# Rows 2 and 3 share one group in the last path of a fused token, attention and mixture kernel

## The chip, the cores and the metric

The kernel runs on all 8 cores of one Trainium2 chip. Every core gets 4 of 32 images and texts and runs the same program on them; the cores don't talk to each other. The metric is the time on the device in microseconds (us), of the slowest of the eight cores. A core has five engines that run their own instruction streams and wait for each other on semaphores: TensorE (PE: matmuls into the 8 banks of PSUM), VectorE (DVE), ScalarE (ACT), GpSimd (POOL) and SyncE (SP, which here only issues transfers).

## What is computed

Each image is cut into 4 overlapping patches, which a matrix and a GELU turn into 4 tokens of 64 numbers; with 128 text tokens that is a sequence of 132 rows of 64. One attention layer follows, and then the layer that the change is in, a mixture of attention experts with a small feed-forward part:

```python
sx = einsum('bsh,ndh->bnsd', x, hl_w) + hl_b            # 4 heads of 16
att = softmax(scores + causal)                          # 4 experts per head
out = where(pad, 0, att @ v)
gs = softmax(out @ gate_w + gate_b)                     # weight of each expert
mixed = sum_e out_e * gs_e
hn = layernorm(mixed + resid)                           # over 16, per head
hx = where(fx == 0, 0, relu(fx @ fc1_w.T + fc1_b))
hx = layernorm(where(fx == 0, 0, hx @ fc2_w.T + fc2_b) + fx)
return hx * softmax(hx @ fgate_w.T)                     # a gate per head
```

The result is added to the layer's input h.

## The kernel before

The sequence of a row of the batch is split into 128 main positions and 4 tail positions. A core has 4 rows (0 to 3), and so 5 tiles for the last path: one of 128 positions for each row, and one (TAIL_TILE) with the 16 tail positions of all four.

The program has three parts. The **opening** makes the tokens and runs the first attention, in two halves of four sequences. The **middle** splits queries and keys into three bf16 parts (ACT `high` and `mid`, DVE `take_rest` and `low`), sends them into stacks by DMA, and then runs the four rows: `pass1` finds each query's largest score (DVE `row_max` reads it off PSUM), `send_maxima` writes it into the stack by a DMA of GpSimd, `pass2` makes scores less maximum, ACT `exp_main` takes the exponential, PE `weigh_b` sums the values, DVE `mask_out` masks them, PE `turn_out` turns them, and ACT `tile_out` puts them into o_tiles. `weigh_b(3)` is L1793 in the kernel before.

The **last path** runs on groups of tiles, C_TILES. In the kernel before there are four groups: row 0, row 1 with the tail tile, row 2, row 3. A group g goes through these steps, the first number in brackets being the line: DVE `c_gates1` (L1287 to L1297), ACT `c_gexp`, DVE `c_mix` (L1306 to L1320), ACT `c_square1`, DVE `c_var1`, GpSimd `c_deviation1` (L608, a power of -1/2), DVE `c_norm1`, PE `c_turn1` (L1858), ACT `c_fxT` (L882), PE `c_first` (L1867), DVE `c_hidden` (L1346), PE `c_second` (L1876), DVE `c_masked` (L1352), PE `c_center2` (L1899), ACT `c_square2`, DVE `c_var2` (L1358), GpSimd `c_deviation2` (L608), DVE `c_head_gates` (L1370 to L1377) and GpSimd `c_affine`, ACT `c_hexp` (L896), DVE `c_result` (L1386 to L1396), and SP `send_out`.

Nothing schedules this at run time. C_PLAN holds a point for each step and group; each engine walks the points in rising order (`run_steps`), first inside the rows (`token_part`) and then for the rest, and executes its own steps in that order. An instruction that waits holds up all that stand behind it on its engine. The order inside the opening and the rows is written out by hand.

TensorE also runs matmuls on a tile named idle whose results nobody reads (`keep_warm`, L1503): WARM, FILL1 and C_WARM say how many stand where. Each is 128x512 in bf16.

Of the kernel before, what the change touches and what calls it, by code (L numbers as in the profile page):

```python
# [25 lines left out]
NH, NE, HD = 4, 4, 16  # L26
# [11 lines left out]
TILES = B + 1  # L38
# [36 lines left out]
C_TILES = ((0, 1), (1, 3), (3, 4), (4, 5))  # L75
# [4 lines left out]
C_BANKS = (5, 6, 0, 1)  # L80
LAST_BANKS = (4, 1)
C2_BANKS = (5, 3, 7, 5)
# [4 lines left out]
    "gates": (11.976, 15.994, 17.41, 18.103),  # L87
    "gexp": (13.967, 16.0, 17.383, 20.963),
    "mix": (15.97, 17.41, 18.027, 20.96),
    "square1": (15.976, 19.07, 20.924, 21.086),  # L90
    "var1": (15.97, 17.437, 20.924, 21.143),
    "deviation1": (16.03, 20.71, 20.964, 26.26),
    "norm1": (17.407, 18.063, 21.083, 26.197),
    "turn1": (19.07, 20.961, 24.111, 26.915),
    "fxT": (19.133, 18.03, 24.09, 27.127),
    "nonzero": (19.103, 20.927, 21.209, 26.23),
    "first": (19.103, 21.179, 26.263, 27.693),
    "hidden": (18.06, 21.086, 26.194, 26.939),
    "second": (20.68, 24.114, 26.933, 27.696),
    "masked": (18.106, 24.117, 26.227, 27.005),  # L100
    "center2": (24.147, 26.909, 27.66, 28.736),
    "square2": (24.126, 26.82, 27.663, 28.773),
    "var2": (24.144, 26.23, 26.936, 28.767),
    "deviation2": (26.82, 26.883, 26.945, 27.63),
    "head_gates": (26.2, 26.96, 27.157, 28.797),
    "affine": (26.88, 26.972, 27.603, 27.669),
    "hexp": (26.96, 28.767, 28.797, 28.803),
    "result": (26.883, 27.633, 28.773, 28.797),
    "send": (24.126, 26.942, 26.191, 28.8)}

C_WARM = {('turn1', 0): 3, ('turn1', 1): 8, ('second', 2): 2}
# [89 lines left out]
def fusion_kernel(nc, x, txt, tokw, ca, c128, c64, fc, masks, out):  # L201
    ctx = ExitStack()
    with ctx:
# [330 lines left out]
        def _(sp):  # L534
# [45 lines left out]
            sp.wait_ge(s_c_out, 16 * (CGROUPS + 1))  # L580

        @block.gpsimd
        def _(pool):
# [83 lines left out]
            send_keys(0)  # L667
            gather4(1)
            send_keys(1)
# [6 lines left out]
            send_maxima(1)  # L676
            rs2(1)
            rs_tok2(1)
# [5 lines left out]
        def _(act):  # L684
# [107 lines left out]
            probs_turned4(0)  # L792
            tok_probs(0)
            probs_turned(0)
            tok_turned(0)
            square2(0)
            tok_square2(0)
            v_out(1)
            turned2(0)
# [109 lines left out]
            def row1():  # L909

                tail_probs(0)
                tail_queries(1)
                exp_main(0, 0)
                exp_main(0, 1)
                m_out(1)
                exp_main(0, 2)
                tok_square2(1)
                square2(1)
                exp_tail(1)
                exp_main(0, 3)  # L920
                tail_queries(2)

            def row2():

                tail_probs(1)
                exp_main(1, 0)
                turned2(1)
                exp_tail(2)
                exp_main(1, 1)
# [4 lines left out]
                tail_queries(3)  # L934
                exp_main(1, 3)
                tile_out(0)

            def row3():

                exp_tail(3)  # L940
                exp_main(2, 0)
                tail_probs(3)
                exp_main(2, 1)
# [6 lines left out]
                token_part(14)  # L950
                token_part(12)
                token_part(15)

            def last_row():

                exp_main(3, 0)
                token_part(16)
                exp_main(3, 1)
                exp_main(3, 2)
                exp_main(3, 3)  # L960
                tile_out(ROW_TILES[2])
                token_part(19)
                token_part(17)
                tile_out(ROW_TILES[3])
                token_part(18)
# [6 lines left out]
            split(0)  # L972
            exps(1)
            split(1)
            split(2)
            values_out()
            probs_turned4(1)
            probs_turned(1)
# [11 lines left out]
        def _(dve):  # L990
# [186 lines left out]
            tok_keys()  # L1177
            variance1(1)
            tok_queries()
# [16 lines left out]
            tok_center2(0)  # L1196
            residual_weights()
            tok_variance2(0)
            ffn_tables()
            norm2(0)  # L1200
            tok_norm2(0)
# [97 lines left out]
            def c_mix(g):  # L1299
# [19 lines left out]
                dve.wait_ge(s_resid, 1)  # L1319
# [84 lines left out]
            def row0():  # L1404

                row_max(0, 0)
                row_max(0, 1)
                row_max(0, 2)
                split_max(0)
                tail_max(0)  # L1410
                add_h1(1)

            def row1():

                row_max(1, 0)
                row_max(1, 1)
                mask_tail(0)
                row_max(1, 2)
                split_max(1)
                tok_h1(1)  # L1420
                tok_center2(1)
                center2(1)
                tail_max(1)
                variance2(1)
                tok_variance2(1)

            def row2():

                row_max(2, 0)
                norm2(1)  # L1430
                row_max(2, 1)
                mask_tail(1)
                tok_norm2(1)
                mask_out(0)
                row_max(2, 2)
                tail_max(2)
                tail_residuals()
                split_max(2)
                token_part(11)
                token_part(10)  # L1440
                mask_tail(2)

            def row3():

                row_max(3, 0)
                tail_max(3)
                mask_out(1)
                row_max(3, 1)
                row_max(3, 2)
                residuals()  # L1450
                split_max(3)
                mask_tail(3)
                token_part(15)
                token_part(12)
                token_part(13)
                token_part(14)

            def last_row():

                mask_out(2)  # L1460
                token_part(17)
                mask_out(3)
                token_part(16)
                token_part(19)
                token_part(18)
# [33 lines left out]
        def _(pe):  # L1499
# [139 lines left out]
            make_z(0)  # L1639
            make_v(0)  # L1640
            keep_warm(WARM["token_norm"], banks[5])
# [12 lines left out]
            keep_warm(WARM["text_norm2"], banks[0])  # L1654
            tok_scores(0)
            keep_warm(WARM["probs"], banks[0])
            turn_tokens(1)
# [14 lines left out]
            tok_turn2(0)  # L1672
            heads_of(0)
            keep_warm(WARM["heads"], banks[0])
            tok_heads(0)
            keep_warm(WARM["token_probs"], banks[0])
            keep_warm(WARM["norm2"], banks[0])
# [231 lines left out]
            def row0():  # L1909
# [6 lines left out]
                keep_warm(WARM["shared_token_probs"], banks[7])  # L1916
                keep_warm(WARM["maxima"], banks[7])
                tok_weigh(1)
                tail_scores(0)
                turn_max(0)  # L1920

            def row1():
# [7 lines left out]
                pass2(0, 0)  # L1930
                tail_scores(1)
                pass2(0, 1)
                pass2(0, 2)
                turn_max(1)
                pass2(0, 3)
                keep_warm(WARM["tail"], banks[4])

            def row2():
# [5 lines left out]
                tail_weigh(1)  # L1944
                pass1(2, 2)
                pass2(1, 0)
                tail_scores(2)
                tok_turn2(1)
                pass2(1, 1)
# [9 lines left out]
            def row3():  # L1959

                pass1(3, 0)
                token_part(12)
                pass1(3, 1)
                weigh_b(1)
                tail_scores(3)
                pass2(2, 0)
                pass1(3, 2)
                pass2(2, 1)
                tail_turn(3)
                turn_out(1)  # L1970
                tail_weigh(3)
                token_part(14)
# [7 lines left out]
            def last_row():  # L1980
# [5 lines left out]
                pass2(3, 3)  # L1986
                turn_out(ROW_TILES[2])
                weigh_b(3)
                token_part(17)
                token_part(19)  # L1990
                turn_out(ROW_TILES[3])
                token_part(16)
# [4 lines left out]
            project(1)  # L1997
            tok_scores(1)
            scores(1)
            project_values()  # L2000
            project(2)
            turn4(1)
            keep_warm(WARM["parts"], banks[7])
            turn(1)
            project(3)
# [108 lines left out]
```

## Time and profile before

| | |
|---|---|
| median of 3 runs | 99.54 us (98.56 to 99.57) |
| profiled execution, its own time | 98.96 us |
| its span on the slowest core (core 0) | 97.2 us |
| spans of the other seven cores | 94.9 to 95.2 us |
| busy on core 0: PE, DVE, ACT, POOL | 82.8, 63.8, 39.6, 34.1 us |
| chain that ended last: PE, DVE, ACT, issue, DMA | 52%, 26%, 9%, 5%, 3% |

The profile is one execution, taken on the slowest core. Span and time differ by 1.76 us, which lie around the first and the last instruction. Busy shares are averages over all three parts; which engine sets the time has to be read part by part, from the chain of waits and from the times at which instructions start. The page also draws TensorE's granted clock over 40 slices of the span, in tenths of full speed: 9 stands for the upper level of 2.4 GHz and 5 for the lower one of 1.2 GHz.

### The profile page before, as it was taken

The numbers are of one execution on the slowest core, as the hardware profiler recorded it, in microseconds if no ns is written. First come the engines' busy times: TensorE is split into PE (matmuls) and PEld (weight loads), VectorE is DVE, ScalarE is ACT, GpSimd is POOL, SyncE is SP. The second block draws the span as 40 slices with busy tenths as digits, with TensorE's granted clock in tenths as the row PEclk, the third lists the DMA queues.
The fourth block names the chain that finished last, engine by engine and source line by source line (L and its number), as shares of the span: only waits on it lengthen the run. The fifth ranks groups of instructions, "written<-read, shape, count | busy, mean of one in ns | idle before, by whom it ended". The sixth has DMA issues, their size and how long they took to land.

```text
span 97.2 us, 1823 instructions; the slowest of 8 cores (94.9 to 97.2 us)
## 1 busy us (share of the span) xinstructions
PE 82.8 (85%) x613; PEld 47.9 (49%) x613; DVE 63.8 (66%) x233; ACT 39.6 (41%) x115; POOL 34.1 (35%) x68
## 2 busy tenths in 40 slices
PE   5999669799889999994779999999997969999500
PEld 1337245376348677662414566656436534655200
DVE  5840674927910727399886782499789999646762
ACT  0602751630335377702247448446755241330310
POOL 7200424000500899893202601000310604559760
PEclk9999999999999999999985999999999999955555
DMA  2967810000000167533333200000000000000001
GB/s 18 309 146 69 290 40 0 0 7 0 0 3 0 49 150 107 115 75 82 93 91 86 70 1 1 9 7 0 0 0 0 3 0 0 0 0 14 0 20 29
DMA packets 6811, 4.57 MB, mean 47 GB/s; under 512 B 2220, under 2 KB 6505, under 8 KB 6802
## 3 DMA queue, kind: packets, MB, share of 16 engines
q1 hardware_dynamic: 5554, 3.39, 15.7%
q10 hardware_dynamic: 576, 0.62, 2.3%
q0 software_dynamic: 672, 0.44, 2.0%
q8 instruction: 5, 0.08, 0.3%
q14 instruction: 4, 0.03, 0.2%
HBM read 2.11 MB, written 0.14 MB: 23 GB/s over the span
## 4 chain that ended last, share of the span: by engine, by line
PE 52%; DVE 26%; ACT 9%; issue 5%; DMA 3%; POOL 2%; DVEq 0%; POOLq 0%
PE bank L1503 10%; PE bank L1760 5%; PE bank L1766 4%; PE bank L1798 3%; DMA qstack<-mpartsT 3%; PE bank L1814 3%; PE bank L1876 2%; ACT probs L717 2%; DVE rest L1206 2%; DVE om L1314 2%; DVE mx L1218 2%; PE bank L1736 2%; PE bank L1899 2%; DVE parts L1211 2%; ACT parts L814 2%
## 5 line engine op out<-in xcount | busy, mean ns | idle before, releaser
L1503 PE MATMUL bank<-idle 128*128 128x512 bf16 x71 | 21.3, 431 | 1.2 <-DVE idle L991 1.2
L608 POOL TENSOR_TENSOR rs<-var,half_neg 128x4 f32<-128x4 f32 (+1 forms) x8 | 9.3, 1172 | 20.5 <-DVE var L1326 18.5
L852 ACT ACTIVATE pT<-bank 128x512 f32<-128x512 f32 x16 | 9.4, 587 | 5.4 <-PE bank L1766 5.1
L1503 PEld LDWEIGHTS bank<-idle 128*128 128x128 bf16 x71 | 6.9, 108 | 9.2 <-issue 4.0
L640 POOL DMA_DIRECT2D kstack<-parts x16 | 8.4, 531 | 6.0 <-ACT parts L809 5.4
L608 POOL TENSOR_TENSOR rstd<-var,half_neg 128x4 f32<-128x4 f32 x4 | 4.1, 1024 | 17.1 <-DVE var L1014 10.1
L1218 DVE TENSOR_REDUCE mx<-bank 128x4 f32<-128x512 f32 (+1 forms) x12 | 7.9, 681 | 0.4 <-PE bank L1740 0.4
L1760 PE MATMUL bank<-masks_sb 128*128 128x512 bf16 x16 | 6.6, 411 | 0.8 <-DMA qstack<-mpartsT 0.8
L1766 PE MATMUL bank<-qstack,kstack 99*128 99x512 bf16 (+1 forms) x16 | 6.6, 414 | 0.0
L1206 DVE TENSOR_TENSOR rest<-bank,parts 128x396 f32<-128x396 f32 x4 | 2.3, 568 | 6.0 <-ACT parts L809 6.0
L665 POOL DMA_DIRECT2D qstack<-mpartsT x3 | 1.8, 615 | 12.3 <-ACT mpartsT L845 12.3
L1736 PE MATMUL bank<-kstack,qstack 96*128 96x64 bf16 (+1 forms) x64 | 5.0, 214 | 0.5 <-DVE mx L1218 0.5
L1736 PEld LDWEIGHTS bank<-kstack,qstack 96*128 96x128 bf16 x64 | 3.8, 105 | 2.7 <-DVE mx L1218 0.9
L1814 PEld LDWEIGHTS bank<-k,u_sb 128*128 128x128 f32 x32 | 4.3, 197 | 0.4 <-DVE u_sb L1241 0.2
L1814 PE MATMUL bank<-k,u_sb 128*128 128x84 f32 x32 | 4.4, 279 | 0.0
L1740 PE MATMUL bank<-masks_sb 128*128 128x256 bf16 (+1 forms) x12 | 3.9, 328 | 0.0
L1211 DVE TENSOR_TENSOR parts<-rest,parts 128x396 bf16<-128x396 f32 x4 | 2.3, 571 | 2.4 <-ACT parts L814 2.4
L717 ACT ACTIVATE probs<-bank,nmax 128x132 f32<-128x132 f32 x8 | 2.3, 371 | 3.6 <-DVE nmax L1024 3.6
L814 ACT ACTIVATE parts<-rest 128x396 bf16<-128x396 f32 x4 | 2.1, 533 | 2.6 <-DVE rest L1206 2.6
L1798 PE MATMUL bank<-pT,va 128*32 128x512 f32 x24 | 3.2, 604 | 0.0
L1899 PE MATMUL bank<-w,zT 64*128 64x80 f32 x10 | 2.9, 405 | 0.4 <-DVE zT L1352 0.4
L1876 PE MATMUL bank<-hT,fc_sb 65*64 65x128 f32 (+1 forms) x8 | 2.5, 399 | 0.8 <-DVE hT L1346 0.8
(251 smaller groups left out, 184.1 us busy)
## 6 DMA issues: line engine op xcount, KB each, us to landing
qstack<-parts SPq DMA_DIRECT2D x22, 66.0 KB, 2.7
k<-in_c SPq DMA_DIRECT2D x1, 522.5 KB
masks_f<-in_masks SPq DMA_DIRECT2D x1, 264.0 KB, 4.9
kstack<-parts POOLq DMA_DIRECT2D x16, 16.5 KB, 3.4
text<-in_txt ACTq DMA_DIRECT2D x2, 128.0 KB, 5.3
tokw_sb<-in_tokw ACTq DMA_DIRECT2D x1, 224.0 KB, 3.5
tokw_sb<-in_tokw SPq DMA_DIRECT2D x1, 192.0 KB, 3.9
kA<-in_ca SPq DMA_DIRECT2D x1, 136.0 KB, 5.7
```

The lines of the kernel that those rows point to most:

```text
L608: return pool.tensor_tensor(rs, var, half_neg[0:rows, 0:n], ALU.pow)
L640: pool.dma_start(kstack[b][in_stack(i)], parts[b][0:P:2, part, QH:PCOLS]).then_inc(keys_in[b], 16)
L852: act.activation(pT[b % 2][:, n, :], banks[2 + n % 2][:, :], ACT.Exp).then_inc(s_ex, 1)
L1218: dve.tensor_reduce(dst, banks[k % 2][:, :].rearrange("p (a t) -> p a t", t=keys), axis=AX, op=ALU.max).then_inc(s_p1_free, 1)
L1503: pe.matmul(bank[:, :], idle[:, 0:P], idle[:], start=True, stop=True)
L1736: pe.matmul(bank[:, i * keys:(i + 1) * keys], qstack[b][0:ROWS, n, cols], kstack[b][0:ROWS, n, 0:keys], start=(i == 0), stop=False)
L1760: pe.matmul(bank[:, :], ident_bf, mask_cols, start=True, stop=False)
L1766: pe.matmul(bank[:, :].rearrange("p (h q) -> p h q", h=NE // 2), kstack[b][0:rows, n, 0:MAIN], by_half(b, n, rows), start=False, stop=True ...
L1798: mm = pe.matmul(banks[4][HP * n:HP * (n + 1), :], va[:, b, n, :], pT[b % 2][:, n, :], start=True, stop=True)
L1814: mm = pe.matmul(bank[0:rows, e * OC:(e + 1) * OC], src, c("wo")[:, e * OC:(e + 1) * OC], start=True, stop=True)
L1876: pe.matmul(c_bank(g)[0:D, 0:n], fc_sb[:, D:2 * D], hT[:, g, 0:n], start=True, stop=True).then_inc(s_fc2, 1)
L1899: mm = pe.matmul(dst, zT[g][:, cols], w2[:], start=False, stop=(t == size(g) - 1 or not early(g)))
```

## The change

Rows 2 and 3 become one group of two tiles. In C_PLAN the fourth column goes, and all points are new. The residual of the last group's second tile is copied from the first, and the order of many steps in the opening and the rows is new, as are the numbers of idle matmuls. Of C_PLAN and of the lists of steps a line or two is shown; the rows below tell the rest.

```diff
-C_TILES = ((0, 1), (1, 3), (3, 4), (4, 5))
+C_TILES = ((0, 1), (1, 3), (3, 5))
-C_BANKS = (5, 6, 0, 1)
+C_BANKS = (5, 6, 0)
-C2_BANKS = (5, 3, 7, 5)
+C2_BANKS = (5, 3, 7)
...
-    "deviation2": (26.82, 26.883, 26.945, 27.63),
+    "deviation2": (26.17, 26.883, 27.63),
...
-C_WARM = {('turn1', 0): 3, ('turn1', 1): 8, ('second', 2): 2}
+C_WARM = {('turn1', 0): 2, ('turn1', 1): 13, ('center2', 2): 7, ('center2', 0): 4}
-FILL1 = {(0, 0): 2, (1, 1): 2, (2, 0): 1}
+FILL1 = {(0, 0): 4}
-WARM = {'text_norm': 5, 'text_norm2': 0, 'inputs': 18, 'text_keys': 1, 'token_norm': 1, 'token_queries': 2, 'probs': 2, 'ones': 2, 'token_probs': 0, 'attended': 8, 'norm2': 3, 'heads': 2, 'parts': 8, 'shared_token_probs': 0, 'tail': 0, 'maxima': 1}
+WARM = {'text_norm': 5, 'text_norm2': 4, 'inputs': 17, 'text_keys': 1, 'token_norm': 0, 'token_queries': 4, 'probs': 2, 'ones': 2, 'token_probs': 0, 'attended': 11, 'norm2': 3, 'heads': 1, 'parts': 4, 'shared_token_probs': 0, 'tail': 0, 'maxima': 4}
...
             split(0)
+            split(1)
             exps(1)
-            split(1)
             split(2)
...
+                if g == CGROUPS - 1:
+                    dve.wait_ge(s_v1, V1.at(1, "y"))
+                    dve.tensor_copy(om[:, 1, :, NE], om[:, 0, :, NE]).then_inc(s_resid, 1)
...
-                dve.wait_ge(s_resid, 1)
+                dve.wait_ge(s_resid, 2 if g == 2 else 1)
...
+            keep_warm(WARM["heads"], banks[0])
             heads_of(0)
-            keep_warm(WARM["heads"], banks[0])
             tok_heads(0)
```

GpSimd, last path, before (-) and after (+); rs is the result of the power, fo_g and fo_b are `c_affine`.

```order
 L608 TENSOR_TENSOR rs<-var,half_neg 128x4
-L608 TENSOR_TENSOR rs<-var,half_neg 128x8
-L608 TENSOR_TENSOR rs<-var,half_neg 128x4 x3
+L608 TENSOR_TENSOR rs<-var,half_neg 128x8 x2
+L608 TENSOR_TENSOR rs<-var,half_neg 128x4
 L649 TENSOR_TENSOR fo_g<-fo,k 128x64
 L651 TENSOR_TENSOR fo_b<-fo_g,k 128x64
 L608 TENSOR_TENSOR rs<-var,half_neg 128x8
-L608 TENSOR_TENSOR rs<-var,half_neg 128x4
 L649 TENSOR_TENSOR fo_g<-fo,k 128x128
 L651 TENSOR_TENSOR fo_b<-fo_g,k 128x128
```

The powers of rows 2 and 3, four of 128x4 before, are two of 128x8 now; the second of them stands at the very end in place of a single-tile one.

VectorE, near the end of the program, before: from the end of `c_head_gates(1)` over `c_masked(3)` (zT), `c_head_gates(2)` and `c_result(1)` to `c_var2(3)`.

```order
L1377 TENSOR_REDUCE hm<-hg 128x2
L1352 TENSOR_TENSOR zT<-bank,fx_nz 64x128
L1370 TENSOR_TENSOR hp<-bank,rs 128x4x4
L1372 TENSOR_TENSOR fo<-bank,rs 128x64
L1375 TENSOR_REDUCE hg<-hp 128x4
L1377 TENSOR_REDUCE hm<-hg 128x1
L1386 TENSOR_REDUCE hsum<-hg 128x2
L1388 RECIPROCAL hinv<-hsum 128x2
L1390 TENSOR_TENSOR fo_h<-fo_b,hg 128x128
L1396 SCALAR_TENSOR_TENSOR res<-fo_h,hinv,h1c 128x64 x2
L1358 TENSOR_REDUCE var<-ysq 128x4
```

The same place after (lines are 3 higher from `c_mix` on): from the end of `c_head_gates(1)` over `c_masked(2)`, `c_result(0)` and `c_result(1)` to `c_var2(2)`.

```order
L1380 TENSOR_REDUCE hm<-hg 128x2
L1355 TENSOR_TENSOR zT<-bank,fx_nz 64x256
L1389 TENSOR_REDUCE hsum<-hg 128x1
L1391 RECIPROCAL hinv<-hsum 128x1
L1393 TENSOR_TENSOR fo_h<-fo_b,hg 128x64
L1399 SCALAR_TENSOR_TENSOR res<-fo_h,hinv,h1c 128x64
L1389 TENSOR_REDUCE hsum<-hg 128x2
L1391 RECIPROCAL hinv<-hsum 128x2
L1393 TENSOR_TENSOR fo_h<-fo_b,hg 128x128
L1399 SCALAR_TENSOR_TENSOR res<-fo_h,hinv,h1c 128x64 x2
L1361 TENSOR_REDUCE var<-ysq 128x8
```

Both results of the earlier groups now stand ahead of the last group's variance, and the last group's masking still stands behind `c_head_gates(1)`.

TensorE, last path, before, from `c_first(2)` (L1867) to `c_center2(3)`.

```order
L1867 MATMUL bank<-fxT,fc_sb 64x128
L1889 MATMUL bank<-w,fxT 128x80
L1899 MATMUL bank<-w,zT 128x80 x2
L1858 MATMUL bank<-kA,yn 64x128
L1876 MATMUL bank<-hT,fc_sb 64x128
L1503 MATMUL bank<-idle 128x512 x2
L1899 MATMUL bank<-w,zT 128x80
L1867 MATMUL bank<-fxT,fc_sb 64x128
L1889 MATMUL bank<-w,fxT 128x80
L1876 MATMUL bank<-hT,fc_sb 64x128
L1899 MATMUL bank<-w,zT 128x80
```

TensorE, last path, after, from the 13 idle matmuls behind `c_turn1(1)` to `c_second(2)`.

```order
L1506 MATMUL bank<-idle 128x512 x13
L1870 MATMUL bank<-fxT,fc_sb 64x256
L1892 MATMUL bank<-w,fxT 128x80 x2
L1879 MATMUL bank<-hT,fc_sb 64x256
L1901 MATMUL bank<-w,fxT 128x80
L1902 MATMUL bank<-w,zT 128x80
L1506 MATMUL bank<-idle 128x512 x4
L1902 MATMUL bank<-w,zT 128x80 x2
L1861 MATMUL bank<-kA,yn 64x128 x2
L1870 MATMUL bank<-fxT,fc_sb 64x256
L1892 MATMUL bank<-w,fxT 128x80 x2
L1879 MATMUL bank<-hT,fc_sb 64x256
```

The last group's steps are half as many and twice as wide, and four idle matmuls stand between `c_center2(0)` and `c_center2(1)`, ahead of the last group's `c_turn1(2)` (L1861).

## Rows read from the trace of the kernel before

**Rows 1.** Spans and mean granted TensorE clock of two cores
```profile
core 0: 97.2 us, clock 0.918
core 1: 95.2 us, clock 0.946
```

**Rows 2.** Page, part 2: granted clock in 40 slices of 2.43 us
```profile
PEclk9999999999999999999985999999999999955555
```

**Rows 3.** Chain of waits, opening and row 0: start us, us, what
```profile
1.18 6.45 PE bank L1503 x18
...
33.76 1.16 ACT probs L717 x4
...
46.25 2.78 DMA qstack<-mpartsT
```

**Rows 4.** Busy time by stretch, end of the program; granted clock third from last
```profile
84.00:85.00 1.00, 1.00 (x7) 0.75 (x6) 0.56 (x4) 0.22 (x1) 0.32 (x2) 0.79 0.00 0
```

**Rows 5.** Timeline, TensorE, last path: start us, us, line, operation
```profile
74.59 1.07 PE L1793 MATMUL bank<-pT,va 128*32 128x256 f32 x16 [0.59 <-ACT o_tiles L866]
...
79.40 1.89 PE L1503 MATMUL bank<-idle 128*128 128x512 bf16 x8
81.22 0.65 PE L1867 MATMUL bank<-fxT,fc_sb 65*64 65x256 f32 x2
...
84.95 1.06 PE L1899 MATMUL bank<-w,zT 64*128 64x80 f32 x4
...
88.52 0.69 PE L1867 MATMUL bank<-fxT,fc_sb 65*64 65x128 f32 x2
```

**Rows 6.** Timeline, VectorE, last path: group 1 (two tiles), then the last result
```profile
69.51 0.34 DVE L1287 RECIPROCAL rden<-o_tiles 128x32 f32<-128x32 f32 x1
...
70.85 0.19 DVE L1297 TENSOR_TENSOR lg<-lg,gm 128x32 f32<-128x32 f32 x1
...
72.07 0.20 DVE L1306 TENSOR_REDUCE gsum<-lg 128x8 f32<-128x32 f32 x1
...
73.91 0.82 DVE L1320 TENSOR_REDUCE y<-om 128x128 f32<-128x640 f32 x1
...
82.49 0.41 DVE L1346 SCALAR_TENSOR_TENSOR hT<-bank,fx_nz 64x256 f32<-64x256 f32 x1
...
87.22 0.28 DVE L1358 TENSOR_REDUCE var<-ysq 128x8 f32<-128x136 f32 x1
...
89.45 0.20 DVE L1370 TENSOR_TENSOR hp<-bank,rs 128x32 f32<-128x32 f32 x1
...
91.20 0.15 DVE L1386 TENSOR_REDUCE hsum<-hg 128x2 f32<-128x8 f32 x1
...
91.77 0.48 DVE L1396 SCALAR_TENSOR_TENSOR res<-fo_h,hinv,h1c 128x64 f32<-128x64 f32 x2
...
94.98 0.28 DVE L1396 SCALAR_TENSOR_TENSOR res<-fo_h,hinv,h1c 128x64 f32<-128x64 f32 x1
```

**Rows 7.** Timeline, GpSimd, last path
```profile
76.15 1.63 POOL L608 TENSOR_TENSOR rs<-var,half_neg 128x8 f32<-128x8 f32 x1 [5.44 <-DVE var L1326]
...
84.80 1.01 POOL L608 TENSOR_TENSOR rs<-var,half_neg 128x4 f32<-128x4 f32 x1 [0.68 <-DVE var L1358]
...
86.60 0.30 POOL L651 TENSOR_TENSOR fo_b<-fo_g,k 128x64 f32<-128x64 f32 x1
...
92.46 1.02 POOL L608 TENSOR_TENSOR rs<-var,half_neg 128x4 f32<-128x4 f32 x1 [0.57 <-DVE var L1358]
```

**Rows 8.** Timeline, ScalarE and SyncE, last path
```profile
78.04 0.45 ACT L866 ACTIVATE o_tiles<-bank 128x336 f32<-128x336 f32 x1 [1.55 <-PE bank L1814]
79.60 0.56 ACT L882 ACTIVATE fxT<-bank,k 64x256 f32<-64x256 f32 x1 [1.11 <-PE bank L1858]
...
90.16 0.48 ACT L896 ACTIVATE hg<-hg,hm 128x4 f32<-128x4 f32 x2 [1.30 <-DVE hm L1377]
...
94.38 0.68 SPq L561 DMA_DIRECT2D out<-res  x1
```

More of the change, by code:

```diff
@@ L79 @@
 POINTS = 4
-C_BANKS = (5, 6, 0, 1)
+C_BANKS = (5, 6, 0)
 LAST_BANKS = (4, 1)
-C2_BANKS = (5, 3, 7, 5)
+C2_BANKS = (5, 3, 7)
 C_PLAN = {
[L87 to L103, printed above, removed]
-    "deviation2": (26.82, 26.883, 26.945, 27.63),
[L105 to L109, printed above, removed]
@@ L111 @@
-C_WARM = {('turn1', 0): 3, ('turn1', 1): 8, ('second', 2): 2}
+    "gates": (11.985, 15.991, 20.921),
+    "gexp": (13.973, 16.024, 20.931),
+    "mix": (15.97, 17.44, 20.967),
+    "square1": (15.994, 18.09, 20.931),
+    "var1": (13.973, 19.1, 21.122),
+    "deviation1": (19.073, 20.954, 24.147),
+    "norm1": (17.413, 18.076, 24.18),
+    "turn1": (19.13, 21.155, 26.936),
+    "fxT": (18.109, 20.924, 26.823),
+    "nonzero": (19.133, 20.927, 26.826),
+    "first": (19.133, 24.096, 27.69),
+    "hidden": (18.06, 21.119, 26.939),
@@ new lines @@
+    "second": (20.954, 24.099, 27.696),
+    "masked": (18.079, 21.152, 26.963),
+    "center2": (26.82, 26.82, 27.699),
+    "square2": (24.123, 26.823, 26.993),
+    "var2": (24.15, 26.23, 28.767),
+    "deviation2": (26.17, 26.883, 27.63),
+    "head_gates": (26.2, 26.96, 28.797),
+    "affine": (26.88, 26.99, 28.767),
+    "hexp": (26.85, 26.933, 27.6),
+    "result": (27.693, 27.702, 28.797),
+    "send": (26.909, 26.853, 26.913)}
+C_WARM = {('turn1', 0): 2, ('turn1', 1): 13, ('center2', 2): 7, ('center2', 0): 4}
@@ L667, in _ @@
             send_keys(0)
+            send_keys(1)
             gather4(1)
-            send_keys(1)
             send_keys(2)
@@ L911, in row1 @@
                 tail_probs(0)
+                exp_main(0, 0)
                 tail_queries(1)
-                exp_main(0, 0)
                 exp_main(0, 1)
+                tok_square2(1)
+                exp_main(0, 2)
                 m_out(1)
-                exp_main(0, 2)
-                tok_square2(1)
+                tail_queries(2)
                 square2(1)
@@ L934, in row2 @@
                 tail_queries(3)
+                tile_out(0)
                 exp_main(1, 3)
-                tile_out(0)
             def row3():
@@ L961, in last_row @@
                 tile_out(ROW_TILES[2])
+                token_part(17)
+                token_part(18)
+                tile_out(ROW_TILES[3])
                 token_part(19)
-                token_part(17)
-                tile_out(ROW_TILES[3])
-                token_part(18)
             def split(b):
@@ L1196, in _ @@
             tok_center2(0)
+            tok_variance2(0)
+            norm2(0)
             residual_weights()
-            tok_variance2(0)
+            tok_norm2(0)
             ffn_tables()
-            norm2(0)
-            tok_norm2(0)
             def take_rest(b):
@@ L1930, in row1 @@
                 pass2(0, 0)
+                pass2(0, 1)
+                turn_max(1)
+                pass2(0, 2)
+                keep_warm(WARM["tail"], banks[4])
                 tail_scores(1)
-                pass2(0, 1)
-                pass2(0, 2)
-                turn_max(1)
                 pass2(0, 3)
-                keep_warm(WARM["tail"], banks[4])
             def row2():
@@ L1997, in _ @@
             project(1)
+            scores(1)
             tok_scores(1)
-            scores(1)
+            project(2)
             project_values()
-            project(2)
+            keep_warm(WARM["parts"], banks[7])
+            project(3)
             turn4(1)
-            keep_warm(WARM["parts"], banks[7])
             turn(1)
-            project(3)
             row0()
```

67 lines of the change are left out of this document (33 added, 34 removed).

## The prediction

> **What bounds the kernel now.** I read the spans of the cores first. Core 0 takes 97.2 us and core 1 takes 95.2 us, at mean clocks of 0.918 and 0.946 [rows 1], so the time is that of one core that has lost clock. The row of the granted clock shows where: it falls in slices 21 and 22, 48.6 to 53.5 us, and once more from slice 36 on, at 85 us [rows 2]. The first fall is on core 0 alone of these two, which is what the 2.0 us between them mostly are.
>
> Then the chain of waits. In the opening TensorE itself stands in it: its 18 idle matmuls run to 7.63 us, and nothing lies between them and the first convolution [rows 3]. Four exponentials of 1.16 us stand between two splits of the middle, and the maxima of row 0 are waited for over a DMA of 2.78 us [rows 3]. From there TensorE is busy nearly all the time until `weigh_b(3)` starts at 74.59 [rows 5]. I call that moment W. The last result ends at 95.26 [rows 6], which is W + 20.7, and the span ends 1.9 us later, when the last output has landed.
>
> Last, the last path. The timelines show what the step of a two-tile group costs, since group 1 has two tiles already: these rows price the new group. Its pow takes 1.63 us where one tile takes 1.02 [rows 7].
>
> **The change, part by part.** The sum is made against the profiled execution, 98.96 us. The median of the runs, 99.54, lies 0.6 above it.
>
> *Opening and middle.* An idle matmul costs about 0.22 us at the upper clock, from eight of them [rows 5]. One fewer ahead of the convolution is -0.22. The others that are added (four ahead of the second turning of the text, three ahead of `turn2(0)`) lie mostly in waits that are there; they can cost up to 0.87 and 0.65. The two that stood behind `heads_of(0)` no longer stand ahead of the tokens' heads, so that the three ahead of the projection end earlier: I take -0.1, half of one. Together -0.3 at the projection. Next, `split(1)` goes ahead of the four exponentials: their 1.16 us leave the chain between the first two splits and come back between the second and the third, where there is more room. I take -0.2 for that. On GpSimd the four transfers of `send_keys(1)` go ahead of `gather4(1)`, behind which `turn4(1)` waits; the splits that now run first cover that, and without this cover it would be four issues of at most 0.68, 2.7 [rows 8]. So the maxima of row 0, and their DMA, start 0.5 earlier. The DMA itself is unchanged. Through rows 1 to 3 TensorE is full; three idle matmuls less there would give up to 0.65, and the new orders (`tail_queries` and `square2(1)` ahead of exponentials on ACT, `mask_out(0)` behind the last maxima of row 2 on DVE) make `tail_turn(1)` and `turn_out(0)` wait. I take these as equal: W moves by -0.5. Bounds: 0, if the added idle matmuls eat it all, and -1.1 with the three taken off as well.
>
> *Tail, from W, with W held at 74.59.* `tile_out(3)`, the last, ends at 78.49 [rows 8]; its place is nearly unchanged. From here the steps of the new group follow, all two tiles wide:
> - `c_gates1` 1.53 (69.51 to 71.04) and its exponential 0.24 (half of the two of `c_hexp`): 80.3 [rows 6, 8]. The new copy of the residual, 64 numbers per partition, lies in that wait; if it did not, it would cost about what a res step does, 0.28.
> - `c_mix` 2.66 (72.07 to 74.73): 83.05 [rows 6].
> - `c_hidden(1)` stands ahead, 0.41, then the variance, 0.28, pow 1.63, and `c_norm1` about 0.3 (a res step): 85.7 [rows 6, 7].
>
> From here TensorE's clock decides. *At the upper level* the two transposes take some 0.4 (an estimate, well under `c_first`), with hand-overs 0.5, fxT 0.56, `c_first` 0.65 and `c_hidden` 0.41, to about 88 [rows 5, 6, 8]. But `c_masked(2)` stands behind `c_head_gates(1)`, whose pow comes third on GpSimd: 85.4, plus 1.0 for row 0, plus 1.1 from there to the end of its `c_affine` (85.81 to 86.90), plus 1.63, is 89.2 [rows 7]. Head gates 0.71 (89.45 to 90.16), masking 0.42 (as `c_hidden`): 90.3. Then both results are ahead of the last variance, 1.05 for two tiles (91.20 to 92.25) and about 0.7 for one (between 0.28 and 1.05): 92.0. Variance 0.3, pow 1.63, head gates 0.71, two exponentials 0.48, result 1.05: 96.2 [rows 6 to 8]. That is +0.9 on 95.26.
>
> *At the lower level* the four idle matmuls take 0.43 each, 1.7, from 84.6, and `c_center2(1)` 1.06 behind them: 87.4 [rows 5]. Transposes, some 0.5, and fxT 0.56 lead to 88.5. `c_first` was 0.69 for 128 columns at the lower level and 0.65 for 256 at the upper one, so 256 at the lower one take about 1.1 [rows 5]: 89.6. `c_hidden` 0.41, `c_second` 1.1, masking 0.42: 91.6. Both results: 93.4. The same 4.2 us of last steps: 97.6, so +2.3. `c_center2(2)` takes 1.06 then [rows 5], beside the results.
>
> Which? From 84 to 85 us TensorE is marked busy for 1.00 of 1.00 us, with small fp32 matmuls, and the clock falls nevertheless, to a mean of 0.79 [rows 4]. The 13 idle matmuls end at about W + 6.8, where the eight ended at W + 6.6, so they move the fall little; the four are short. I expect the fall near W + 10 to W + 11, with the four idle matmuls half through, and take +1.7, between the ends. The Trainium skill, "TensorE: Matmul & The Clock Gate", section "Why this matters for your kernels", advises to keep TensorE continuously busy so as to hold the clock; by that rule the 17 idle matmuls would hold it and the tail would cost +0.9. In this trace the engine was busy at the fall too.
>
> *Output.* The last group has two tiles to send and one semaphore for both. Issues follow each other at 0.68 us [rows 8]: +0.6. Bounds: 0, if the two land together, and 0.7.
>
> **Sum:** 98.96 - 0.5 + 1.7 + 0.6 = 100.8 us.
>
> **Rivals.**
> 1. *The clock stays up in the tail.* The idle matmuls speak for it, [rows 4] against it. 98.96 - 0.5 + 0.9 + 0.6 = 100.0.
> 2. *The first fall, at 50 us, does not come on the slowest core.* Core 1 shows that it need not [rows 1]. It decides if all eight cores are spared. Without the 2.0 us: 98.8, and below 98.5 if the tail is near its upper-clock price too. Against it: two idle matmuls ahead of row 1's maxima are taken out, just ahead of that DMA.
> 3. *Merging is almost free* (the other side: faster). If what an instruction costs is mostly its start, then a group of two costs what one tile does: two pows save 0.6 each, and the 6.0 us of two-tile VectorE steps, gates to result, shrink by up to a third. 98.96 - 0.5 + 1.7 + 0.6 - 3.2 = 97.6. It decides from a saving of 2.2 us on. Against it: pow is 1.63 to 1.02, and two res steps take 0.48 where one takes 0.28 [rows 6, 7]. The Trainium skill, "VectorE: DVE Perf Modes", section "The TRN2 errata — SBUF-src ops pay a fixed extra latency per instruction", says that such instructions pay a fixed cost each, so that the larger the operand the smaller its share; taken to the end, that is this rival and its time. Of this the pair of res steps shows a saving of 0.08 us in 0.56.
> 4. *The first fall becomes longer or comes earlier,* since TensorE has fewer idle matmuls ahead of row 1's DMA and waits more there. Half of those 2.0 us again: 101.8. The lower clock in slices 21 and 22 speaks for it; the three that are added ahead of `tok_weigh(1)` speak against it.
>
> **How the numbers follow.** Chances: forecast 0.48, rival 1 0.15, rival 2 0.15, rival 3 0.09, rival 4 0.13. The predicted time is the forecast's, 100.8. The range reaches from rival 2 with a cheap tail, 98.4, to 102.3: the lower-clock tail (101.4) plus the 0.6 by which the median lies above the profiled run, plus 0.3 of rival 4; it leaves out most of rival 3 and the far end of rival 4. The forecast's own range is 99.9 to 102.0. About 1% is what a measurement of this kernel can tell from no change, 98.5 to 100.5. Faster: rival 3 and 0.06 of rival 2, 0.15. Same: the rest of rival 2, 0.11 of rival 1 and 0.15 of the forecast, 0.35. Slower: the remainder, 0.50.
>
> **What would show it.** In the profile after: the first convolution starts some 0.2 us earlier, the projection 0.3 and W 0.5 (against a core with the same falls). `c_gates1` of the last group starts within 0.3 us of W + 3.9, its `c_mix` ends near W + 8.5, and the last pow starts at W + 17.7 (upper clock) to W + 19.1, with both earlier results directly ahead of the last variance on VectorE. The last result ends at W + 21.6 to W + 23.0 against W + 20.7. I am wrong if the last group's masking does not wait for `c_head_gates(1)` or a late `c_second`, if the last pow starts before W + 17, or if W moves by more than a microsecond on cores without the first fall.

## The result and the profile after

The changed kernel takes **102.76 us** (median of 4 runs, 102.04 to 102.85), the kernel before 99.56 beside it. The ratio is 1.043, with a 95% interval of 1.035 to 1.050: slower by 3.2 us, where 1.2 over the median was forecast (100.8). The profiled execution took 102.67 us. Here and below, a median is over all executions of a kernel and a ratio over those that aren't counted as slow, so a ratio need not be the quotient of two medians.

The spans of four cores and the page's row of the granted clock (40 slices of 2.52 us; [rows 1, 2] before):

```profile
core 0: 100.3 us, clock 0.887
core 1: 100.1 us, clock 0.924
core 2: 95.8 us, clock 0.950
...
core 4: 100.9 us, clock 0.889
```

```profile
PEclk9999999999999999999556999999999999555555
```

Three of the eight cores need 100 us or more, while core 2 is within 0.9 us of the undisturbed cores of before. The row is that of core 4, the slowest. The first of its two falls (the **first fall** from here on) fills slices 20 to 22 (5, 5, 6), where before only slice 22 was at the lower level and 21 partly. The busy time by stretch gives the times (the granted clock is third from last):

```profile
core 4: us, PE busy (x) PEld busy (x) DVE busy (x) ACT busy (x) POOL busy (x), PEclk, DMA share, GB/s
44.00:46.00 2.00, 1.24 (x23) 0.76 (x20) 1.83 (x8) 0.37 (x1) 0.29 (x2) 1.00 0.31 77
46.00:48.00 2.00, 1.01 (x17) 0.61 (x15) 1.80 (x5) 0.83 (x3) 0.54 (x1) 0.94 0.34 83
48.00:50.00 2.00, 1.86 (x20) 0.73 (x20) 1.73 (x10) 0.34 (x1) 0.00 (x0) 0.50 0.31 76
50.00:52.00 2.00, 2.00 (x11) 0.44 (x10) 1.17 (x4) 1.39 (x5) 0.00 (x0) 0.50 0.32 79
52.00:54.00 2.00, 2.00 (x15) 1.17 (x16) 1.27 (x5) 1.92 (x6) 0.78 (x2) 0.50 0.39 100
54.00:56.00 2.00, 2.00 (x31) 1.00 (x29) 1.33 (x3) 0.42 (x2) 1.38 (x2) 0.86 0.30 78
```

A mean of 0.94 over 2 us is 0.24 us at 0.50, so the clock fell at 47.8; 0.86 is 0.56 us, so it rose at 54.6. These are 6.8 us at the lower level (1.2 GHz). Worked out alike, core 0 of before fell for 3.4 us, from 50.4 to 53.9. Of the other cores after, 0 and 1 have a first fall of 6.8 us too and core 3 one of 3.4, so four of eight have one; before it was core 0 alone. Ahead of the fall TensorE waited for much of 44 to 48 us; where the pace halves, it is full.

Starts read from the timelines, before on core 0 and after on core 4, both the slowest of their execution (us):

| stretch | before | after | difference | forecast |
|---|---|---|---|---|
| first convolution starts at | 7.57 | 7.71 | +0.14 | -0.22 |
| from there to `pass2(0, 0)` | 41.50 | 40.88 | -0.62 | -0.28 |
| to `turn_out(0)` | 8.91 | 9.71 | +0.80 | 0 |
| to W, `weigh_b(3)` | 16.61 | 16.67 | +0.06 | 0 |
| to the end of the last result | 20.67 | 23.52 | +2.85 | +1.7 |
| to the end of the span | 1.94 | 2.41 | +0.47 | +0.6 |

They add up to 3.70, the difference of the two profiled executions (102.67 - 98.96 = 3.71). So 0.80 us lie in the stretch of the first fall and 2.85 in the tail. Two rows give W on core 4 and on core 2, which has no first fall:

```profile
74.97 1.07 PE L1796 MATMUL bank<-pT,va 128*32 128x256 f32 x16 [0.59 <-ACT o_tiles L866]
```

```profile
71.84 1.07 PE L1796 MATMUL bank<-pT,va 128*32 128x256 f32 x16 [0.59 <-ACT o_tiles L866]
```

Then the chain of waits on core 4 (start us, us, what; [rows 5, 7] before), and VectorE and GpSimd on core 2, whose clock stays up to 86.2:

```profile
85.03 1.54 PE bank L1506 x4
86.57 1.07 PE bank L1902 x4
...
88.86 1.11 PE bank L1870 x2
89.97 1.07 PE bank L1892 x4
91.04 1.06 PE bank L1879 x2
...
94.50 1.66 POOL rs L608
```

```profile
86.42 0.21 DVE L1373 TENSOR_TENSOR hp<-bank,rs 128x32 f32<-128x32 f32 x1 [0.85 <-POOL rs L608]
...
87.02 0.41 DVE L1355 TENSOR_TENSOR zT<-bank,fx_nz 64x256 f32<-64x256 f32 x1
87.35 0.14 DVE L1389 TENSOR_REDUCE hsum<-hg 128x1 f32<-128x4 f32 x1
...
89.08 0.29 DVE L1361 TENSOR_REDUCE var<-ysq 128x8 f32<-128x136 f32 x1
```

```profile
89.44 1.65 POOL L608 TENSOR_TENSOR rs<-var,half_neg 128x8 f32<-128x8 f32 x1 [1.66 <-DVE var L1361]
```

Core 4 is bound by TensorE at the lower level: from 85.03 to 92.10 it has no gap but the wait for `fxT`. Core 2 is bound by the order on VectorE: masking (zT) stands behind the head gates, which waited 0.85 us for their pow, and 1.7 us of results stand ahead of the variance. It starts the last pow at W + 17.6, core 4 at W + 19.5; the last result ends at W + 21.6 and W + 23.5. All eight cores end at one of the two: five at W + 21.6, three (whose clock falls by W + 10.6) at W + 23.3 to W + 23.6.

### The profile page after: what moved, and what is told of

Its sections match the earlier page's. It is cut to its first block, busy times and chain, and to the rows that moved or that the text cites. A ratio compares the mean times of both kernels' runs of the same rounds, so it can differ in the third digit from the quotient of the medians.

```text
span 100.9 us, 1812 instructions; the slowest of 8 cores (95.7 to 100.9 us)
## 1 busy us (share of the span) xinstructions
PE 89.3 (89%) x626; PEld 50.1 (50%) x626; DVE 62.1 (62%) x211; ACT 38.9 (39%) x111; POOL 32.8 (33%) x64
## 4 chain that ended last, share of the span: by engine, by line
PE 63%; DVE 18%; POOL 5%; issue 4%; ACT 4%; DMA 3%; DVEq 0%; ACTq 0%; POOLq 0%
PE bank L1506 12%; PE bank L1763 5%; PE bank L1769 5%; PE bank L1817 3%; POOL rs L608 3%; PE bank L1801 3%; DMA qstack<-mpartsT 3%; PE bank L1692 2%; POOL rstd L608 2%; PE bank L1739 2%; DVE mx L1218 2%; PE bank L1879 2%; PE bank L1516 2%; PE bank L1767 1%; PE bank L1548 1%
## 5 line engine op out<-in xcount | busy, mean ns | idle before, releaser
L1506 PE MATMUL bank<-idle 128*128 128x512 bf16 x88 | 26.4, 445 | 1.3 <-DVE idle L991 1.2
L608 POOL TENSOR_TENSOR rs<-var,half_neg 128x8 f32<-128x8 f32 (+1 forms) x6 | 8.6, 1446 | 23.4 <-DVE var L1329 20.1
L1506 PEld LDWEIGHTS bank<-idle 128*128 128x128 bf16 x88 | 8.8, 110 | 12.3 <-issue 5.8
L608 POOL TENSOR_TENSOR rstd<-var,half_neg 128x4 f32<-128x4 f32 x4 | 4.1, 1016 | 17.6 <-DVE var L1014 11.1
L1763 PE MATMUL bank<-masks_sb 128*128 128x512 bf16 x16 | 7.1, 441 | 0.1
L1769 PE MATMUL bank<-qstack,kstack 99*128 99x512 bf16 (+1 forms) x16 | 7.1, 446 | 0.0
L1902 PEld LDWEIGHTS bank<-w,zT 64*128 64x128 f32 x10 | 2.2, 294 | 2.2 <-DVE zT L1355 1.3
L896 ACT ACTIVATE hg<-hg,hm 128x4 f32<-128x4 f32 x5 | 1.3, 288 | 4.9 <-DVE hm L1380 4.9
```

The lines of the kernel that those rows point to most:

```text
L608: return pool.tensor_tensor(rs, var, half_neg[0:rows, 0:n], ALU.pow)
L1506: pe.matmul(bank[:, :], idle[:, 0:P], idle[:], start=True, stop=True)
L1763: pe.matmul(bank[:, :], ident_bf, mask_cols, start=True, stop=False)
L1769: pe.matmul(bank[:, :].rearrange("p (h q) -> p h q", h=NE // 2), kstack[b][0:rows, n, 0:MAIN], by_half(b, n, rows), start=False, stop=True ...
```

## The experiments

Three questions: which half of the change costs what, why the first fall grew, and what the tail's price is made of. Medians are given beside those of the kernel before in the same session, 98.56, 98.25 and 98.33 us for the three sets of runs.

**The grouping alone (x_group_old_order).** Order of the opening and rows 0 to 2, FILL1 and WARM as before; C_PLAN, the copied residual and the order of row 3 and the last row as in the change:

```diff
-C_TILES = ((0, 1), (1, 3), (3, 4), (4, 5))
+C_TILES = ((0, 1), (1, 3), (3, 5))
...
-C_WARM = {('turn1', 0): 3, ('turn1', 1): 8, ('second', 2): 2}
+C_WARM = {('turn1', 0): 2, ('turn1', 1): 13, ('center2', 2): 7, ('center2', 0): 4}
```

> Only the grouping: C_TILES, C_PLAN, C_WARM, the copied residual and the order of row 3 and the last row are those of the change; the opening, rows 0 to 2, FILL1 and WARM are those of before. Theory (the change loses in two places: the tail, +2.9 us from W on a core whose clock falls in the tail and +1.9 on one whose clock stays, and a first fall that lasts 6 us in place of 3): the first fall is that of before, at most 3.5 us and on few cores, the tail stays W + 21.6 to W + 23.6, and the time is 101.2 to 102.2 us. Rival (all of the loss is the grouping, the rest is neutral): 102.5 to 103.

Measured: 101.27 us, ratio 1.035 (1.028 to 1.041). Six cores end at W + 21.6 or W + 21.7, two at W + 23.6 and W + 23.75, and these two have the longest spans, 99.3 and 99.5. One core has a first fall, of 6.8 us and not the 3.5 expected, but it is not the slowest. So the grouping costs 2.7 us by itself, most of it in the tail. About 0.45 of it lies ahead of W: from `turn_out(0)` to W it is 17.06 us on core 0, where before took 16.61. The change itself takes 16.67 there; which step of the old order costs the 0.4 was not looked into.

**The order alone (x_order_4_groups).** The other half:

```diff
-FILL1 = {(0, 0): 2, (1, 1): 2, (2, 0): 1}
+FILL1 = {(0, 0): 4}
...
             split(0)
+            split(1)
             exps(1)
-            split(1)
```

> Only the order: the opening, rows 0 to 2, FILL1 and WARM are those of the change, and four groups with C_PLAN and C_WARM of before follow. Theory (the idle matmuls taken out of row 1 cost a longer first fall): three or more cores at the lower clock for about 6 us between 47 and 54 us, W at 74.4 to 76, tail W + 20 to W + 21, time 99.5 to 100.5 us. Rival (the order gains its 0.5 us and the falls come by chance): first falls on one core at most and 98.6 to 99.2 us.

Measured: 99.59 us, ratio 1.017 (1.007 to 1.026). Six cores are at the lower level for 6.8 us between 45.8 and 54.8, and take 95.7 to 97.7 us; the two without the fall take 93.6 and 94.4, less than any core of before. The page of its slowest core:

```profile
PEclk9999999999999999999855799999999999955555
```

The order gains on a core that keeps its clock, and loses more on the cores that don't.

**The idle matmuls taken out of before (x_before_no_fill), and put back after (x_change_with_fill).**

```diff
-FILL1 = {(0, 0): 2, (1, 1): 2, (2, 0): 1}
+FILL1 = {(0, 0): 2}
```

> The kernel before without its two idle matmuls ahead of pass1(1, 1) and the one ahead of pass1(2, 0). Theory (these three kept the clock up): falls of about 6 us between 47 and 54 us on three cores or more, 100 to 101 us. Rival (the fall comes by chance, the three are idle work that costs 0.6 us): the same single short fall, 99.0 to 99.5 us.

Measured: 99.77 us, ratio 1.018 (1.010 to 1.026). Seven of eight cores fall, five of them for 6.8 us and two for 3.4. Nothing else was changed: three idle matmuls fewer make the kernel 1.2 us slower, about as much as the whole new order did (ratios of 1.018 and 1.017).

```diff
-FILL1 = {(0, 0): 4}
+FILL1 = {(0, 0): 4, (1, 1): 2, (2, 0): 1}
```

> The changed kernel with before's two idle matmuls ahead of pass1(1, 1) and one ahead of pass1(2, 0) put back, four ahead of pass1(0, 0) kept. Theory (these three kept the clock up): the first fall is 3.5 us at most or gone, W 0.8 to 1.5 earlier on the slowest core, 101 to 102 us. Rival (the fall follows from the wait for the maxima's transfer, whatever stands ahead of it): falls of 6 us stay on three cores or more, 102.5 to 103 us.

Measured: 101.11 us; the times scatter too widely for an interval. In its profile no core has a first fall, and `pass2(0, 0)` to `turn_out(0)` takes 7.8 to 8.6 us. The slowest core (98.6 us) differs from the others in the tail alone: its clock falls at W + 10.2 and it ends at W + 23.7, where seven end at W + 21.6 or W + 21.7. The page of the slowest core of each, first before without the three, then the change with them:

```profile
PEclk9999999999999999999755899999999999955555
```

```profile
PEclk9999999999999999999999999999999997555555
```

Each run differs from its own kernel in these three matmuls alone. Taken out of before, they leave a first fall on seven cores where there was one; put into the change, they leave none where there were four. What they covered in the change shows in a row of each kernel, TensorE on core 0 of before and on core 4 of after, with what ScalarE waited for in the second, and VectorE's tail maximum (nmt) in both, before first:

```profile
46.00 0.61 PE L1503 MATMUL bank<-idle 128*128 128x512 bf16 x2
```

```profile
46.98 0.30 PE L1833 MATMUL bank<-kA,pt_row 128*128 128x128 f32 x1 [0.81 <-ACT pt_row L821]
```

```profile
46.43 0.40 ACT L821 ACTIVATE pt_row<-st_m,nmt 128x132 f32<-128x132 f32 x1 [0.83 <-DVE nmt L1266]
```

```profile
45.44 0.29 DVE L1266 TENSOR_REDUCE nmt<-st_m 128x1 f32<-128x132 f32 x1
```

```profile
46.10 0.29 DVE L1266 TENSOR_REDUCE nmt<-st_m 128x1 f32<-128x132 f32 x1
```

In the new order `add_h1(1)` stands ahead of the first row's tail maximum on VectorE. From the first convolution nmt starts 38.4 us later in place of 37.9, so `tail_turn(0)` waits 0.81 us, close behind the place from which the two idle matmuls were removed. Put back, they leave 0.38 us of this wait (x_change_with_fill, core 3).

**Only the pair (x_order_pair_4), all three (x_order_fill_4), or more of them in before (x_before_four).** The first two have the new order and four groups.

```diff
-FILL1 = {(0, 0): 4}
+FILL1 = {(0, 0): 4, (1, 1): 2, (2, 0): 1}
```

> The order of the change in the opening and rows 0 to 2 with four groups, as in the run order_4_groups, and the three idle matmuls put back. Theory (the order gains 0.5 us and loses it again to the longer first fall alone): no first fall, spans of 94 to 95 us on all cores, 96.8 to 97.8 us, faster than both kernels. Rival (the waits of the new order themselves cost what it gains): 98 to 99 us.

Measured: 97.47 us, ratio 0.995 (0.991 to 1.000), no first fall on any core, spans of 93.9 to 95.3.

```diff
-FILL1 = {(0, 0): 4}
+FILL1 = {(0, 0): 4, (1, 1): 2}
```

> As the run order_fill_4 (order of the change, four groups, idle matmuls put back), but with the two ahead of pass1(1, 1) alone and none ahead of pass1(2, 0). Theory (the falls begin at 45.5 to 48 us, ahead of pass1(2, 0) at 52 us, so the pair alone holds the clock): no first fall on any core and 97.0 to 97.6 us. Rival (all three are needed): first falls of 3.4 us or more on some cores, 98.2 to 99 us.

Measured: 97.58 us, ratio **0.990 (0.986 to 0.994)**, 1% faster than before. No core falls between 45 and 54 us. One core falls for 3.4 us at 41.5, which was not expected; its span is 94.8, not the longest. The pair is enough against the fall between 45 and 54 us.

```diff
-FILL1 = {(0, 0): 2, (1, 1): 2, (2, 0): 1}
+FILL1 = {(0, 0): 2, (1, 1): 4, (2, 0): 1}
```

> The kernel before with four idle matmuls ahead of pass1(1, 1) in place of two. Theory (before's own first fall, which is on one core in some executions, has the same cause): no first fall on any core; W at most 0.45 us later, as two more idle matmuls at 0.22 stand ahead of row 1's maxima; 97.2 to 98.2 us. Rival (before's fall has another cause): a core with a fall of 3.4 us stays in the profile or in the spread of the times, 98.5 to 99.5 us.

Measured: 98.43 us, ratio 1.000 (0.994 to 1.005): between the two expectations. The profile has no first fall, and the cores take 95.4 to 95.8 us, some 0.5 more than the 94.9 to 95.2 of before's cores without a fall. Of this, 0.26 lies between the first convolution and W (66.11 us on core 1, before 65.85) and is the price of two idle matmuls; on the mean of the cores, the first convolution also starts 0.3 later. In other executions a single core still took 96.8 to 97.1. So two more buy nothing in before.

**The tail: order, four idle matmuls, thirteen.** All of these have the three idle matmuls put back, so that the tail alone is left. First, two points of C_PLAN:

```diff
-    "masked": (18.079, 21.152, 26.963),
+    "masked": (18.079, 21.152, 26.955),
-    "var2": (24.15, 26.23, 28.767),
+    "var2": (24.15, 26.23, 27.69),
```

> The changed kernel with the three idle matmuls put back (as in the run change_with_fill), and two points of C_PLAN moved: the last group's masking goes ahead of c_head_gates(1), its variance ahead of both results. Theory (at the upper clock the last pow starts late because masking waits behind the head gates' pow and the variance behind two results): cores that keep the clock end at W + 20.4 to W + 21.0 in place of W + 21.6; cores whose clock falls near W + 10 gain 0.5 us at most, since they wait for TensorE there and not for VectorE. Rival (the pow of the gates sets it on GpSimd): W + 21.6 stays.

Measured: 101.14 us, too scattered for an interval. Cores that keep the clock end at W + 20.7 to W + 21.0 in place of W + 21.6; the four that fall near W + 10 end at W + 23.3 to W + 23.7, as without the edit. Both as the theory had it: the order matters at the upper level only.

```diff
-C_WARM = {('turn1', 0): 2, ('turn1', 1): 13, ('center2', 2): 7, ('center2', 0): 4}
+C_WARM = {('turn1', 0): 2, ('turn1', 1): 13, ('center2', 2): 7}
```

> The changed kernel with the three idle matmuls put back, and without the four idle matmuls behind c_center2(0). Theory (on a core whose clock falls near W + 10 these four stand on the path for 1.5 to 1.7 us, and at the upper clock they lie in a wait): cores that keep the clock still end at W + 21.6, the others at W + 21.8 to W + 22.3 in place of W + 23.6. Rival (the four hold the clock on the other cores): most of the cores fall near W + 10, and the time does not drop.

Measured: 99.91 us, ratio 1.018 (1.009 to 1.028). Now all eight cores fall between W + 10.5 and W + 12.5 and end at W + 21.8 to W + 22.1. Each side was half right: the four cost 1.5 us on a core that has fallen, and they hold the clock on the others (seven of eight in x_change_with_fill).

```diff
-C_WARM = {('turn1', 0): 2, ('turn1', 1): 13, ('center2', 2): 7, ('center2', 0): 4}
+C_WARM = {('turn1', 0): 2, ('turn1', 1): 8, ('center2', 2): 7, ('center2', 0): 4}
```

> The changed kernel with the three idle matmuls put back, and eight idle matmuls behind c_turn1(1), as before, in place of 13. Theory (the 13 moved the fall from W + 10 to W + 14 and later on five cores of eight): all cores fall between W + 10 and W + 11.5 and end at W + 23 to W + 24. Rival (the number does not matter, the wider steps hold the clock): the share of cores with a fall near W + 10 stays below one half and those with a late one end at W + 21.6 or, with five idle matmuls less, earlier.

Measured: 101.82 us, ratio 1.035 (1.022 to 1.048). Seven of eight cores fall between W + 8.5 and W + 11.2, and end at W + 22.8 to W + 24.75; one keeps the clock to W + 15 and ends at W + 21.6. The thirteen were worth it, short of "all cores".

**The tail at its cheapest, without the clock (x_tail_order_no_four) and with it (x_tail_hold).** The first is x_tail_order without the four:

```diff
-C_WARM = {('turn1', 0): 2, ('turn1', 1): 13, ('center2', 2): 7, ('center2', 0): 4}
+C_WARM = {('turn1', 0): 2, ('turn1', 1): 13, ('center2', 2): 7}
```

> The grouping at its cheapest: the changed kernel with the three idle matmuls put back, masking and variance of the last group moved ahead as in the run tail_order, and without the four idle matmuls behind c_center2(0). Theory (the new group itself costs more than two of one tile, since its steps at the end are twice as wide and nothing lies beside them): all cores fall near W + 10 to W + 12 and end at W + 21.2 to W + 22.1, time 99 to 99.8 us. Rival (order and idle matmuls were the whole loss of the tail): W + 20.5 at most, and 98 us or less.

Measured: 100.03 us, ratio 1.015 (1.010 to 1.021); all cores fall, and end at W + 21.9 to W + 22.1. The second is x_tail_order with four more:

```diff
-C_WARM = {('turn1', 0): 2, ('turn1', 1): 13, ('center2', 2): 7, ('center2', 0): 4}
+C_WARM = {('turn1', 0): 2, ('turn1', 1): 13, ('first', 1): 2, ('turn1', 2): 2, ('center2', 2): 7, ('center2', 0): 4}
```

> As the run tail_order (the three put back, masking and variance ahead, the four behind c_center2(0) kept), with two more idle matmuls behind c_first(1) and two behind c_turn1(2), where TensorE waits 0.5 and 0.65 us. Theory (the fall near W + 10 comes from these thin places): no core falls before W + 14, all end at W + 20.7 to W + 21.2, and the time is 98 to 98.8 us. Rival (small fp32 matmuls bring the fall, whatever fills the waits): some cores still fall near W + 10 and end at W + 23.5 to W + 24.5, 101 to 102 us.

Measured: 98.74 us, ratio **1.006 (1.001 to 1.012)**. No core falls before W + 15, and all eight end at W + 20.6 to W + 20.8. TensorE and VectorE on core 4 (its W is 73.23; of the second pair of added matmuls the trace holds one), and the clock on the page, which is that of core 1:

```profile
81.48 0.60 PE L1506 MATMUL bank<-idle 128*128 128x512 bf16 x2
82.06 0.65 PE L1879 MATMUL bank<-hT,fc_sb 65*64 65x256 f32 x2
...
83.24 1.04 PE L1506 MATMUL bank<-idle 128*128 128x512 bf16 x4
...
85.26 0.38 PE L1506 MATMUL bank<-idle 128*128 128x512 bf16 x1
```

```profile
87.72 0.42 DVE L1355 TENSOR_TENSOR zT<-bank,fx_nz 64x256 f32<-64x256 f32 x1 [0.76 <-PE bank L1879]
...
89.44 0.29 DVE L1361 TENSOR_REDUCE var<-ysq 128x8 f32<-128x136 f32 x1 [0.71 <-ACT ysq L888]
```

```profile
PEclk9999999999999999999999999999999999997597
```

The added idle matmuls lie in waits: `c_second(1)` follows 0.58 us after the pair starts, and waited 0.5 us in the same place without it. Masking now waits for TensorE and the variance for its square, neither for a step in front of it. With these edits 0.6% remains of the 4.3%, and the grouping still gains nothing: the same order with four groups and the three idle matmuls has 0.995 (x_order_fill_4). The tails can be compared at the same clock, since on core 0 of x_order_fill_4 it falls as late (W + 15.2, and W + 15.6 on core 4 of x_tail_hold). The last results of that core (W = 73.38) and of core 4 of x_tail_hold:

```profile
92.81 0.28 DVE L1396 SCALAR_TENSOR_TENSOR res<-fo_h,hinv,h1c 128x64 f32<-128x64 f32 x1
```

```profile
93.32 0.48 DVE L1399 SCALAR_TENSOR_TENSOR res<-fo_h,hinv,h1c 128x64 f32<-128x64 f32 x2
```

Four groups end at W + 19.7, the group of two at W + 20.6: with the clock up that long in both, it still costs 0.9 us.

## Why the forecast was right in its direction and too small

The forecast was slower at a chance of 0.50, and 102.76 lies 0.5 above the range. The profiled executions lie 3.7 us apart where 1.8 was forecast, and two steps failed: the tail, taken as +1.7 "between the ends" where it cost 2.85, and W, taken as -0.5 where it moved by +0.38. Point by point:

- **W moves by -0.5: near on cores without a first fall, and a step that failed on the slowest.** From the first convolution to W it is 65.85 us on core 1 of before and 65.36 on core 2 of after, both without a first fall. That is -0.49 where the sum had -0.28 (its other -0.22 lies ahead of the convolution), so the total was partly luck. Cores 6 and 7 have 65.5 and 65.4, but core 5, without a first fall as well, has 66.6: it waits 1.09 us for the transfer of row 1's maxima. On core 4, W is +0.38 and not -0.5, outside the bounds of 0 and -1.1. The step is the sentence on rows 1 to 3, where "three idle matmuls less there would give up to 0.65" and the new orders make two steps wait: "I take these as equal". It priced the idle matmuls at their length. They were worth the clock: without them before loses 1.2 us (x_before_no_fill), and with them no core of the change has a first fall in the profile (x_change_with_fill). This was rival 4, with a price of 1.0 us, which is close to the 0.80 and 1.2 measured, and too small a chance, 0.13. The price was luck in part: it is half of the 2.0 us between cores 0 and 1 of before, which were read as mostly the first fall. From `pass2(0, 0)` to `turn_out(0)` these cores take 8.91 and 7.83, so the fall is 1.1; the rest is their tails, W + 20.7 and W + 19.7. With all eight cores spared, rival 2 had only that 1.1 and the tail to gain. What spoke for rival 4 was underweighted: the two were taken out ahead of a transfer that is waited for. What spoke against it, three more idle matmuls ahead of `tok_weigh(1)` at 42 us, did not help at 46.
- **Opening -0.3 at the projection: right in size by luck.** The sum had -0.22 from the idle matmul ahead of the first convolution and -0.1 behind it. The convolution started 0.14 later on the slowest core, and cores differ by 1.46 us there (below), so the -0.22 can't be seen. From the convolution to the projection it is 22.66 before and 22.36 after, three times what was forecast there.
- **The tail at the upper level, +0.9 (W + 21.6): right to 0.1 us**, and so were its steps: `c_gates1` at W + 4.0, the end of `c_mix` at W + 8.45 (the working's 80.3 + 2.66 is 82.96, though, and not 83.05), the last pow at W + 17.6, masking behind the gates and results ahead of the variance. x_tail_order took just these two waits away, and 0.6 to 0.9 us went.
- **The tail at the lower level, +2.3 (W + 23.0): the mechanism right, 0.5 too small.** The steps up to the end of `c_first` agree to 0.1 us (forecast W + 15.0, measured 89.97, W + 15.0). Then the four matmuls on `fxT` of `c_center2` (L1892, 1.07 us) stand ahead of `c_second`, and the working went straight to it, leaving only 0.41 of `c_hidden` between. They are in the order shown for TensorE and were not counted.
- **+1.7, between the two ends: the wrong choice.** The time is that of the slowest of eight cores, and three of eight fell early. Where a core can go either way, the sum has to take the dear end, as soon as it is likely that one core goes there. Taking +2.85 for +1.7 is 1.15 of the 1.9 us missed (0.6 by the choice, 0.55 by the price of the lower level); W is 0.88, and the output gave 0.13 back.
- **That the clock "falls nevertheless" though TensorE is busy [rows 4]** was read as a sign that idle matmuls would not hold it. x_no_four_idle and x_tail_hold show that they do. That the 13 "move the fall little" was wrong too: with eight, seven cores of eight fall by W + 11.2 (x_eight_idle), with 13 one (x_change_with_fill) or three (the change itself). The Trainium skill, "TensorE: Matmul & The Clock Gate", section "Why this matters for your kernels", advises against long idle gaps between bursts of matmuls, since the clock drops after one. Here the clock of core 4 fell at W + 10.4, and from W to there no wait of TensorE is longer than this one:

```profile
83.79 0.65 PE L1879 MATMUL bank<-hT,fc_sb 65*64 65x256 f32 x2 [0.51 <-DVE hT L1349]
```

The measurement asks for more than the advice: x_tail_hold adds four idle matmuls in waits of 0.5 and 0.65 us, and the fall near W + 10 is gone on eight cores of eight.

- **Output +0.6**: measured 0.47.
- **Rival 3, merging almost free**: no. The pow of two tiles takes 1.65 here, the pair of res steps 0.48, as in [rows 6, 7]. On its shortest tail, W + 20.6 to W + 20.8 in x_tail_hold, the group of two is still no earlier than the four groups of before, W + 19.7 to W + 20.7.

What stays open: why, in one execution, some cores fall and others with the same instructions don't. No experiment here was made to find out.

## What to carry to other kernels

An idle matmul in front of a wait is not priced at its own 0.22 us alone but at the clock that it may hold, 1.2 us here for three (two more in before held nothing further), so when idle matmuls are removed or a wait moves on TensorE, list the waits that lose their cover, and fill each again. The time is that of the slowest core: where a clock fall strikes some cores and not others, take the sum with the fall. When the path is bound by an engine at its lower level, count each of its instructions on the path, also those of another step that happen to stand between.

## What was not expected of the hardware

In the opening the granted clock reads 1.00 while idle matmuls come at half pace, one every 0.43 us in place of 0.22. The trace holds no record of the clock for these first microseconds: its first one starts at 6.8 us on core 4 and at 4.1 on core 7, where the pace doubles, and without a record the view prints 1.00. So the 9s at the start of a clock row show nothing. When the pace rises differs by core, so that the same 17 take 6.59 us on core 4 and 5.24 on core 7; from 5 to 6 us four of them are seen on core 4, six on core 7:

```profile
1.18 6.59 PE L1506 MATMUL bank<-idle 128*128 128x512 bf16 x17 [1.18 <-DVE idle L991]
```

```profile
1.18 5.24 PE L1506 MATMUL bank<-idle 128*128 128x512 bf16 x17 [1.18 <-DVE idle L991]
```

```profile
5.00:6.00 1.00, 1.00 (x4) 0.45 (x3) 0.00 (x0) 0.00 (x0) 0.00 (x0) 1.00 0.28 78
```

```profile
5.00:6.00 1.00, 1.00 (x6) 0.46 (x5) 0.00 (x0) 0.00 (x0) 0.00 (x0) 1.00 0.62 177
```

So the first convolution starts between 6.25 and 7.71 us on the cores of one execution, a spread larger than most terms of the sum; a forecast of 0.2 us there can't be seen on one core.
